# Side jobs of the experts' stage put in another order, and the W1 products grouped two and two

### What does this kernel compute?

```python
x = layernorm(x + attention(x))                 # B=2, N=1024, D=256, 16 heads
x_n  = l2norm(layernorm(x) * gamma + beta) * scale
logits   = einsum('bnd,des->bnes', x_n, l2norm(mu))   # E=16 experts, S=128 slots
dispatch = softmax(logits, over n)
combine  = softmax(logits, over all e and s)
slot_in  = einsum('bnd,bnes->besd', x_ln, dispatch)
h        = gelu(slot_in @ W1 + b1)              # H=64
slot_out = h @ W2 + b2
x = layernorm(x + einsum('bsd,bns->bnd', slot_out, combine))
```

### Which lines change?

It works on the order of the list and on the buffers that this order needs. The first two `mu` tiles are split in the attention stage into buffers that it shares with the experts. W1's parts have two buffers and are split one unit earlier. The pieces of the W1 product stand two and two after the gathers of a unit's second and fourth step, for all units after the first two. The `mu` split of a unit's last step stands ahead of the shifts, and `keep` of that step behind `widened_b`. In units with `u % 4 == 3` the second output product moves to the next step. At the end, the last gelu stands ahead of the shifts, the last shifts and exponentials go in column halves (DVE has the first half, POOL the second), and the last normalisation is done in two parts: tiles 0 to 5 on ACT and tiles 6 and 7 on DVE, with three stores in place of two. The first sequence's final rows are normalised on ACT.

```diff
+        if H == total - 2 and n in (4, 6):
+            plan.extend([(kind, "mu", n // 2 - 2) for kind in ("weights_hi", "weights_lo")])
...
+        wkv_sb, wq_sb = shared["parts_0"], shared["parts_1"]
...
+                    source = {"q": raw_q[:, :, :], "k": raw_kv[:, :, :], "v": raw_kv[:, :, :], "mu": slot_vectors[:, :, n % 2 * S:(n % 2 + 1) * S]}[who]
+                    w = (wkv_sb, wq_sb)[n] if who == "mu" else weights_at(who, n)
...
-        if s == experts + 5:
-            put(("vary_3", 0), ("std_3", 0))
-        if s == experts + 6:
-            put(("inv_3", 0))
-
-    split_mu(0)
+
     split_w1(0)
-    split_mu(1)
+    split_mu(2)
     begin(0)
-    split_mu(2)
+    split_w1(1)
 
...
+        last_unit = v == units - 1
+        unfolded = live and u % 4 == 3
+        if s == experts + 6 and sequences > 1:
+            put(("vary_3", 0, 0))
...
-        if ripe and j == 0:
-            if last_unit:
-                put(("weight", v, 1), ("weight", v, 0))
-            if not changed:
-                put(("gelu", v))
+        if ripe and j == 0 and not changed and not last_unit:
+            put(("gelu", v))
+        if s == experts + 8 and sequences > 1:
+            put(("std_3", 0, 0), ("inv_3", 0, 0))
         if ahead and not change:
             put(("logits", s + 1))
+        if ripe and j == 1 and unfolded:
+            put(("output", v, 1))
         if j in (1, 3) and live:
             inverse(s // 2)
         if ahead and not change:
             put(("top", s + 1))
+        if ripe and j == 1 and unfolded:
+            slots(v, 1)
+        if j == 3:
+            split_mu(s + 3)
         if s in (0, 1, 2) and sequences > 1:
             moments(1, ((0, 1), (2, 3, 4), (5, 6, 7))[s])
-        if s in (experts + 7, experts + 8, experts + 10, experts + 11) and sequences > 1:
-            normal(0, (7, 8, 10, 11).index(s - experts))
         if s == experts - 2 and sequences > 1:
             turn_units(1, (0, 1))
             put(("later_unit", 1, 2), ("later_unit", 1, 3))
@@ -1123,34 +1129,51 @@
             if u % 4:
                 put(("fade", u), ("faded", u))
         if ahead and not change:
-            put(("exp", s + 1), ("keep", s + 1))
-        if ripe and j == 0:
-            put(*[("weight", v, k) for k in ((3, 2) if last_unit else (0, 1))])
+            put(("exp", s + 1))
+            if j != 3:
+                put(("keep", s + 1))
+        if ripe and j == 0 and not last_unit:
+            put(*[("weight", v, k) for k in (0, 1)])
         if ripe and j == 1 and not last_unit:
             weight_parts(v, 2)
         if j in (1, 3) and live:
             put(("gather", s // 2))
         if j == 1 and live:
             put(("gathered", s // 2))
-            fold(u + 1, 0)
+            if u:
+                fold(u + 1, 0)
+                fold(u + 1, 1)
         if j == 3 and live:
-            put(("wide", u, 0), ("widened_a", u), ("wide", u, 1), ("widened_b", u))
-            put(*[("shift", u, k) for k in range(4)] if ahead else [("shift", u, 0), ("shift_last", u, 1), ("shift", u, 2)])
+            put(("wide", u, 0), ("widened_a", u), ("wide", u, 1))
+            if ahead:
+                put(("widened_b", u))
+                if not change:
+                    put(("keep", s + 1))
+                put(*[("shift", u, k) for k in range(4)])
         if j == 3 and live:
             put(("gathered", s // 2))
-            fold(u + 1, 2)
+            if u:
+                fold(u + 1, 2)
+                fold(u + 1, 3)
+        if j == 3 and live and not ahead:
+            put(("gelu", u))
+            put(*[("shift_last", u, k) for k in range(4)])
+            put(("widened_b", u))
+            put(*[("shift", u, k) for k in range(4)])
         if j == 2 and live:
-            fold(u + 1, 1)
+            if u == 0:
+                fold(1, 2)
+                fold(1, 3)
         if j == 0 and live:
-            fold(u, 3)
+            if u == 0:
+                fold(1, 0)
+                fold(1, 1)
...
-        if j == 3 and live and not ahead:
-            put(("shift_last", u, 3))
...
+            put(*[("weight", v, k, half) for half in range(2) for k in range(4)])
...
-        split_mu(s + 3)
-        if j == 0:
-            split_w1(u + 1)
+        if j != 3:
+            split_mu(s + 3)
+        if j == 2:
+            split_w1(u + 2)
         early(s)
-    spread(units - 1, (4, 5, 6, 7))
-    put(("vary_3", sequences - 1), ("std_3", sequences - 1), ("inv_3", sequences - 1))
-    for quarter in range(4):
-        normal(sequences - 1, quarter)
+        if sequences > 1:
+            finish(0, {experts + 2: (0,), experts + 3: (1, 2), experts + 4: (3, 4, 5), experts + 5: (6, 7)}.get(s, ()))
+        if s in (experts + 10, experts + 11) and sequences > 1:
+            put(*[("normal_a", 0, 4 * (s - experts - 10) + t) for t in range(4)], ("store", 0, s - experts - 10))
+    b = sequences - 1
+    for part, ts in enumerate(((4, 5), (6, 7))):
+        for t in ts:
+            spread(units - 1, (t,))
+            finish(b, (t,))
+        put(("vary_3", b, part), ("std_3", b, part), ("inv_3", b, part))
+        if part == 0:
+            put(*[("normal_a", b, t) for t in range(6)])
+            put(("store", b, 0), ("store", b, 1))
+    put(("normal_3", b), ("store", b, 2))
...
-                        act.wait_ge(done["fold"], count("fold", u - 1, 3))
-                    nc.scalar.activation(w1_parts[:, 0, :, :], w1_of(u), ACT.Copy
+                    if u >= 2:
+                        act.wait_ge(done["fold"], count("fold", u - 2, 3))
+                    nc.scalar.activation(w1_parts[:, u % 2, 0, :, :], w1_of(u), ACT.Copy
                                          ).then_inc(done[kind], 1)
                 if kind == "folded_a":
...
+                if kind == "normal_a":
+                    b, t = which
+                    act.wait_ge(done["inv_3"], count("inv_3", b, 0))
+                    nc.scalar.activation(flat(y_row(b, t)), flat(y_row(b, t)), ACT.Identity, bias=offset_1[:, b, t:t + 1],
+                                         scale=inv_1[:, b, t:t + 1]).then_inc(done[kind], 1)
...
-                    nc.vector.tensor_tensor(kept(v, k), kept(v, k), peak_wide[:, :], ALU.subtract).then_inc(done[kind], 1)
+                    nc.vector.tensor_tensor(kept(v, k)[:, 0:BANK], kept(v, k)[:, 0:BANK], peak_wide[:, 0:BANK], ALU.subtract).then_inc(done[kind], 1)
...
+                    for t in (TILES - 2, TILES - 1):
...
-                    nc.gpsimd.tensor_tensor(kept(v, k), kept(v, k), peak_wide[:, :], ALU.subtract).then_inc(done[kind], 1)
+                    cols = slice(BANK if v == UNITS - 1 else 0, N)
+                    nc.gpsimd.tensor_tensor(kept(v, k)[:, cols], kept(v, k)[:, cols], peak_wide[:, cols], ALU.subtract).then_inc(done[kind], 1)
```

More of the change, by code:

```diff
@@ L1010, in spread, with finish @@
                 put(("spread", v, t), ("combine", v, t))
-                if v % 4 == 3:
-                    put(("finish", v // 4, t), ("stats_3", v // 4, t))
+                if v == units - 1 and t < 4:
+                    finish(sequences - 1, (t,))
+    def finish(b, ts):
+        for t in ts:
+            put(("finish", b, t), ("stats_3", b, t))
     def weight_parts(v, k):
@@ L1164, in plan_experts @@
             if ripe and not last_unit:
-                output(v)
+                put(("output", v, 0))
+                if not unfolded:
+                    put(("output", v, 1))
         if s == experts - 2 and sequences > 1:
@@ L1220, in count @@
         return at[(kind, *which)] + 1
+    STORED = {b: ((0, 4), (4, 6), (6, 8)) if b == B - 1 else ((0, 4), (4, 8)) for b in range(B)}
     SMALL = ("gather", "fold", "output")
@@ L1307, in y_row, with tiles_of @@
             return y_sb[:, b * TILES + t:b * TILES + t + n, :]
+        def tiles_of(b, part):
+            return slice(0, TILES) if b < B - 1 else (slice(0, TILES - 2), slice(TILES - 2, TILES))[part]
         def flat(tile):
@@ L1361, in _ @@
                 if kind == "store":
[L1362 to L1366, removed]
+                    b, part = which
+                    first, past = STORED[b][part]
+                    if ("normal_a", b, past - 1) in at:
+                        sp.wait_ge(done["normal_a"], count("normal_a", b, past - 1))
+                    else:
+                        sp.wait_ge(done["normal_3"], count("normal_3", b))
+                    sp.dma_start(out_d[b].rearrange("(t p) d -> p t d", p=P)[:, first:past, :],
+                                 y_sb[:, b * TILES + first:b * TILES + past, :]).then_inc(stored, 16)
+            sp.wait_ge(stored, 16 * kinds["store"])
         @block.tensor
@@ L1421, in _ @@
                         pe.wait_ge(done["unit_lo"], TILES // 2)
-                    pe.wait_ge(done["mu_lo"], g + 1)
+                    if g >= 2:
+                        pe.wait_ge(done["mu_lo"], count("mu_lo", g))
                     if g:
@@ L1573, in _ @@
```

(41 more changed lines are left out.)

59 lines of the change are left out of this document (25 added, 34 removed).

### Where does the old version spend its time?

How to read it: one execution, slowest core, us unless ns; L and a number is a source line. 1 busy time by engine, 2 the same in 40 slices (tenths; PEclk the granted TensorE clock), 3 DMA queues, 4 the chain that set the end, 5 groups by cost and what they waited for, 6 DMA issues and landing times. The chain is left out here.

```text
span 1241.9 us, 23545 instructions
## 1 busy us (share of the span) xinstructions
PE 1149.9 (93%) x8096; PEld 1055.3 (85%) x8096; DVE 821.8 (66%) x1902; ACT 785.9 (63%) x1638; POOL 709.7 (57%) x481
## 2 busy tenths in 40 slices
PE   4899999999989999999899999998899989988976
PEld 3798998899989998999799889996688878877866
DVE  4565675666676578567666567774866666967666
ACT  2566666666666667687667667653758866646551
POOL 2767667657755775776855667401349535616440
PEclk9999999999999999999999999998989999989997
DMA  3231211121111121112111121101011001101100
GB/s 97 81 107 44 56 31 44 30 56 44 31 26 39 42 50 31 43 33 54 44 31 27 48 60 27 27 2 30 23 26 27 25 19 31 31 9 35 28 8 34
DMA packets 48772, 47.57 MB, mean 38 GB/s; under 512 B 13064, under 2 KB 43272, under 8 KB 48400
## 3 DMA queue, kind: packets, MB, share of 16 engines
q1 hardware_dynamic: 48368, 45.99, 14.4%
q10 hardware_dynamic: 288, 0.07, 0.0%
HBM read 24.03 MB, written 2.10 MB: 21 GB/s over the span
## 5 line engine op out<-in xcount | busy, mean ns | idle before, releaser
L535 PE MATMUL ring<-kT,qT 128*128 128x384 f32 (+5 forms) x1152 | 245.7, 349 | 9.8 <-ACT exps L700 3.9
L700 ACT ACTIVATE exps<-ring,neg_max 128x128 f32<-128x128 f32 (+7 forms) x256 | 189.4, 743 | 61.6 <-DVE neg_max L844 60.8
L844 DVE CUSTOM_DVE_ANT_0 ring<-ring,hidden 128x128 f32<-128x128 f32 (+7 forms) x256 | 191.6, 769 | 33.9 <-PE ring L535 33.2
L535 PEld LDWEIGHTS ring<-kT,qT 128*128 128x128 f32 x1152 | 186.4, 190 | 22.6 <-issue 5.4
L717 ACT ACTIVATE exp_parts<-turned 128x512 fp32r<-128x512 f32 x192 | 114.5, 597 | 134.3 <-PE turned L550 112.6
L550 PE MATMUL turned<-ident,exps 128*128 128x128 f32 x1152 | 178.7, 273 | 8.6 <-DVE exp_parts L862 4.5
L571 PE MATMUL mix<-exp_parts,v_parts 128*128 128x256 f32 x1152 | 183.8, 295 | 0.4 <-DVE exp_parts L862 0.4
L550 PEld LDWEIGHTS turned<-ident,exps 128*128 128x128 f32 x1152 | 141.5, 141 | 26.8 <-issue 7.5
L862 DVE TENSOR_TENSOR exp_parts<-turned,exp_parts 128x512 fp32r<-128x512 f32 x192 | 131.9, 687 | 33.5 <-ACT exp_parts L717 33.3
L571 PEld LDWEIGHTS mix<-exp_parts,v_parts 128*128 128x128 f32 x1152 | 148.8, 189 | 0.6 <-DVE exp_parts L862 0.6
L968 POOL TENSOR_TENSOR cos_part<-taken,cos_sb 128x1024 f32<-128x1024 f32 x38 | 91.2, 2400 | 98.7 <-ACT taken L668 98.7
(11 more groups left out here) (218 smaller groups left out, 2252.8 us busy)
## 6 DMA issues: line engine op xcount, KB each, us to landing
rotated<-taken SPq DMA_DIRECT2D x76, 256.0 KB, 3.7
raw_q<-in_L_attn_Wq_dram SPq DMA_DIRECT2D x32, 128.0 KB, 3.6
raw_o<-in_L_attn_Wo_dram SPq DMA_DIRECT2D x32, 128.0 KB, 3.4
ffn_mu_next<-in_L_ffn_mu_dram SPq DMA_DIRECT2D x28, 128.0 KB, 2.4
y_sb<-in_L_attn_x_dram SPq DMA_DIRECT2D x2, 1024.0 KB, 7.6
exps_and_mu<-in_L_ffn_mu_dram SPq DMA_DIRECT2D x1, 2048.0 KB, 9.8
ffn_w_sb<-in_L_ffn_W_dram SPq DMA_DIRECT2D x8, 256.0 KB
out_dram<-y_sb SPq DMA_DIRECT2D x4, 512.0 KB, 3.1
```

The lines of the kernel that those rows point to most:

```text
L535: last = nc.tensor.matmul(ring_cols(item, half * BANK, piece), qT[:, H % QUERIES, a, i * P:(i + 1) * P], kT[:, G % 2, m, half * piece:(hal ...
L700: nc.scalar.activation(dst, tile, ACT.Exp, bias=neg_max[:, H % 2, i:i + 1], scale=-1.0, accum_out=row_sum[:, H % 2, i:i + 1]).then_inc(don ...
L844: nc.vector.tensor_tensor_reduce(tile, tile, later, -1.0, 3.0e38, ALU.add, ALU.min, neg_max[:, H % 2, i:i + 1]).then_inc(done[kind], 1)
```

### How fast was the old version?

| | before |
|---|---|
| median of 3 runs, us | 1241.58 |
| profiled execution, its own time, us | 1244.05 |
| its span, us | 1241.9 |
| PE busy, us (share) | 1149.9 (93%) |
| DVE busy, us (share) | 821.8 (66%) |
| ACT busy, us (share) | 785.9 (63%) |
| POOL busy, us (share) | 709.7 (57%) |
| mean granted PE clock | 0.975 |

### What did the forecast say?

TensorE was taken to set the experts' stage's time, its work unchanged. Gains 1.2 + 3.4 + 2.9 + 4.6 + 2 + 0.5 = 14.6 us, less 3 us of new waits, gave 1241.6 - 11.6 = 1230 us, range 1222 to 1238.

### Did it help?

Run time went down by 1.7%.

The changed kernel takes 1220.92 us (median of 4 runs, 1219.74 to 1221.12) against 1242.09 us for the kernel before (4 runs, 1241.29 to 1244.05): 21.2 us less, a ratio of 0.9825 with a 95% interval of 0.9808 to 0.9842. The ratio is the record's own figure and not the quotient of the two medians, which is 0.9830. On another chip the same two kernels gave 0.9825 again (0.9803 to 0.9847).

What follows compares the result with a forecast made beforehand.

Steps and rivals of the forecast that it cites:

- the clock: Behind the last gelu's wait: half of 5.58 against 3.10 us for 24 products, with some for the output product, 2 us.
- The tail: Last normalisation: 2 tiles in place of 8 on DVE, 2.0 us less, against 1.5 for first-part statistics; net 0.5 us.
- The new waits that were set against the gain: Two W1 products in a row leave later steps without filler and need both small buffers: 3 us lost.
- the strongest way to the other side: Paired products and late keep idle PE 2 us more in each of 8 units: 1246 us; slower by over 0.2%: 0.05.
- The last gelu: At the end, PE's 5.1 us wait for a gelu behind the shifts; moved ahead of them, 4.6 us back.
- Mu: PE's waits for mu's low part: 1.2 us back at the experts' stage's start, all 3.4 us behind the shifts.
- The second unit's products in the first unit's 2.9 us wait: Early in the first unit, PE waits for exponentials of logits; the second unit's W1 products fill in: 2.9 us back.

### Why was the prediction right in its direction and wrong in its size?

The prediction was 1230 us, a gain of 11.6 us, with 1222 as the lower end. The measured gain is 21.2 us. The main cause of it is that TensorE is idle 11.2 us less in the experts' stage and, for the same matmuls, busy 8.5 us less, because less of its work falls into stretches at the lower of its two clocks (1.2 in place of 2.4 GHz; the granted clock is 0.97 in place of 0.96 over the first 31 steps and 1.00 in place of 0.89 from there to the last matmul). The two profiled executions differ by 24.0 us, 12.4 more than predicted. Of that, 6.5 are the clock (8.5 against 2) and 3.3 are idle time: 12.1 less 3 us were predicted, and 11.2 went from the first logits on and 1.3 ahead of them. The tail is 0.9, and 1.7 are the attention stage, whose length differed between these two executions.

- **The clock was the term that was mis-sized.** The prediction gave it 2 us, at the end of the kernel only, as half of a difference between two rows. It measured 8.5 us: 3.9 behind the last gelu's wait and 4.6 spread over the 31 steps before. Filling the gelu's wait with 41 useless matmuls, with the gelu no sooner, brought the 8 output and 24 spread matmuls from 3.78 and 5.58 us to 1.99 and 3.25. Filling a 3.4 us wait for mu in the middle brought the step behind it from 10.4 to 7.7 us. So each of these two waits cost, besides its own length, the slow matmuls behind it. At the last gelu the whole difference should have stood in the sum and not half of it, and the 31 steps should have had a term at all. What that term should be cannot be read from a wait's length: behind one wait of 3.61 us, the same in two kernels, the next 32 matmuls took 2.83 us in the kernel before and 1.97 us where the mu split stood ahead of the shifts. The Trainium skill, "TensorE: Matmul & The Clock Gate", section "What's actually happening", has the array's clock gated between half and full by how busy the engine has just been; the two fillings agree with it, by 3.9 and 2.7 us.
- **The new waits that were set against the gain, 3 us for two W1 products in a row, were a wrong step.** Put alone into the kernel before, the paired products gave 9.1 us; its 31 steps have 4.5 us less idle and 4.9 us less busy time. With that the loss that was the strongest way to the other side, 2 us in each unit, has no support. A new wait did come, 5.2 us, from another part: the first sequence's finish products, moved away from their combine into a step where GpSimd's shifts run; beside these VectorE took 2.54 and 1.90 us for products that take 0.45 to 0.49 while GpSimd rests, and each ended 0.29 us after the shift during which it began. The Trainium skill, "SBUF — State Buffer", section "Who interferes with whom", says that a VectorE instruction with two SBUF inputs contends with a GpSimd instruction that reads SBUF, for a port pair that is locked exclusively; the two ends agree with it. With the first sequence's finish, statistics and normalisation put back the kernel was 4.7 us faster still (0.9787 of the time before).
- **The last gelu: right, and its wait well sized.** 4.6 us were predicted for the wait, and 5.2 us went, all but 0.9 of the stretch's idle time. With the last unit's order alone the kernel took 9.1 us less, since the clock came with it.
- **Mu: the waits were right.** The first logits wait 1.24 us in place of 2.50 (1.2 predicted), and the 3.4 us behind the shifts went. The mu split ahead of the shifts, alone, gave 5.0 us, but its idle time is only 0.8 us less over all 31 steps; 4.3 us of its busy time went, 2.6 of them in two steps where the same wait of 3.61 us stayed and the clock behind it no longer fell.
- **The second unit's products in the first unit's 2.9 us wait: right**; that step's idle time is 0.17 us in place of 2.90. Half of it came back in the next step, which is idle 1.47 us in place of 0.07.
- **The tail: right and a little low**, 0.5 us predicted; put back, it is 1.6 us in the profile.

The sum of the parts comes out, but that is luck in part. The last unit's order, the pairs, the mu split and the first split give 9.1 + 9.1 + 5.0 + 1.7 = 24.9 us, each alone; with 1.6 for the tail and less 4.7 for the moved finish this is 21.8, and the whole change has 21.7 by the same reckoning. Yet the pairs are not worth the same in every order: taken out of the changed kernel they cost only 2.9 us, and taken out of the version with the finish put back 0.6, and neither is apart from none. In these two kernels the pairs still save 4.4 and 2.5 us of idle time, and busy time rises by 1.8 and 1.9 us with them. In the changed kernel the clock is below 0.95 in steps 6, 21, 23 and 25 (0.86, 0.81, 0.88, 0.90), without the pairs in steps 1, 2, 21 and 25 (0.84, 0.77, 0.91, 0.91): the low stretches do not only grow or shrink, they move. That the clock gives and takes is shown; which idle time costs clock and which does not, the runs do not settle.

The fastest version tried leaves the finish of the first sequence as it was, and `keep` too: 0.9773 (0.9753 to 0.9794), 1216.9 us where the kernel before took 1243.7. It is not told apart from the version with the finish alone put back (0.9787).

### What carries over to other kernels?

Where TensorE sets the time, price a wait as its length and the slower matmuls behind it: compare the rows of one shape on both sides of the wait, and where they differ take the whole difference as what its removal can give there. Test it by filling the wait with matmuls whose result is overwritten, and look at the whole time as well: filling one gave 2.7 us at its place and 1.6 us in all, because a later wait, no longer than before, then cost more clock. Where a part's gain is clock, its trial in the old order does not give its worth in the new one (here 9.1 us and at most a few), so try each again in the order that is left at the end; and side work moved off its place must be looked at beside what the other engines do there, since one part of this change cost 4.7 us in a kernel that became 21 us faster (a part that took the finish, the statistics and the normalisation of the first sequence together).

### What did the runs show of the hardware that was not expected?

- Of three single parts that shortened TensorE's 31 steps (the pairs, the mu split, and the first mu split in attention), the first two cut their busy time by 4.9 and 4.3 us for the same matmuls, the second with hardly any idle time less, and the third by 2.2 us with none.
- A wait of TensorE of 3.61 us was followed by 32 matmuls in 2.83 us in one order and in 1.97 us in another.
- VectorE's product of two operands in SBUF took 1.90 to 2.56 us beside GpSimd's operations on 1,024 columns and 0.45 to 0.49 us without them, and three times it ended 0.29 us after the GpSimd operation. A copy out of PSUM beside a shift (in the kernel with the finish put back) took 0.67 us, as elsewhere.
- Less idle time is not always more clock: with `keep` put back TensorE was idle 24.2 us in place of 22.2 and busy 301.5 in place of 304.5.
